# A graph layer's start reordered, and the products of a batch made in one VectorE instruction for 16 tiles

### What is the reference?

```python
h0 = relu(layernorm(x))                         # 3125 x 16
h = silu(edge_attr @ W1 + b1)                   # 100000 x 64
We = (h @ W2 + b2).reshape(-1, 16, 16)
msg = einsum('ei,eio->eo', h0[src], We)
aggr = segment_sum(msg, dst) / max(count, 1)
out = layernorm(aggr + h0 @ root + bias) * ln_w + ln_b
result = x + silu(out + h0)
```

### What was edited?

`products` makes one instruction for 16 tiles in slot 2, and TensorE waits for it once per batch. The one-hots of a batch three ahead are made in slot 1 on VectorE. At the start the order on SyncE, ScalarE, TensorE and VectorE is different: the loads of the indices, the one-hots of batches 1 and 2, the span lists, the root product and the load of the destinations stand elsewhere. GpSimd has one wait more, on the products of the batch whose buffer it writes. The batches of width 11 (the last three) select 10 tiles and gather 6, in place of 9 and 7.

```diff
@@ -43,7 +43,7 @@
     return SPANS[r]
 
 
-PICKS_OF = {2: (11, 11), 3: (11, 10), 4: (10, 10), 5: (10, 10), 6: (10, 10), 7: (10, 10), 8: (10, 9), 9: (9, 9), 10: (9, 9), 11: (9, 9)}
+PICKS_OF = {2: (11, 11), 3: (11, 10), 4: (10, 10), 5: (10, 10), 6: (10, 10), 7: (10, 10), 8: (10, 9), 9: (9, 9), 10: (9, 9), 11: (10, 10)}
 PICKS = [PICKS_OF[span_of(n // PER_ROUND)][n % PER_ROUND] for n in range(NB)]
 PICK_ROW = max(PICKS) * P
 PER_PICK_BANK = 2
@@ -354,12 +354,13 @@
             sp.wait_ge(s_row, 1)
             load_picks(1)
             load_features(1)
-            sp.wait_ge(s_rel, 2)
+            sp.wait_ge(s_hots, 2)
             load_picks(2)
             for c in range(2, EAB):
                 load_features(c)
+            load_picks(PIXB)
+            sp.wait_ge(s_spanw, 2)
             sp.dma_start(more_table.rearrange("(r k) -> r k", k=HALF), span_more[:, :]).then_inc(s_spand, 16)
-            load_picks(PIXB)
             sp.wait_ge(s_spand, 16)
             sp.dma_start(mores[:, :], more_table.rearrange("(a k) -> a k", a=1)).then_inc(s_span, 16)
             for n in range(PIXB, NB):
@@ -396,6 +397,7 @@
                 if n >= MXB:
 
                     pool.wait_ge(s_further, (n - MXB) // PER_ROUND + 1)
+                    pool.wait_ge(s_prod, n - MXB + 1)
                 for t in range(fetched(n)):
                     at = FETCH_AT[n] + t
                     pool.indirect_dma_start(
@@ -473,26 +475,24 @@
                                      scale=-1.0 / SCALE).then_inc(s_hots1, 1)
 
             hidden(0)
-            act.dma_start(dst_sb[:, :], dst_edge).then_inc(s_dst, 16)
             act.wait_ge(s_xT, CH)
             full = WINS * C // P
             rest = WINS * C - full * P
             nc.scalar.activation(xT[:, 0:full, :], pT[:, 0:full * P].rearrange("p (k n) -> p k n", n=P), ACT.Copy)
             nc.scalar.activation(xT[0:rest, full, :], pT[0:rest, full * P:(full + 1) * P], ACT.Copy).then_inc(s_xTc, 1)
+            act.wait_ge(s_row, 1)
+            act.dma_start(dst_sb[:, :], dst_edge).then_inc(s_dst, 16)
             act.dma_start(root_diag[:, :], root_rows).then_inc(s_rootd, 16)
             act.wait_ge(s_small, 2)
+            distances(1)
+            hots(1)
             hidden(1)
             for k, part in enumerate((slice(0, FIRST), slice(FIRST, NT))):
                 act.wait_ge(s_rel, k + 1)
                 nc.scalar.activation(nodes[:, part], base[k][0:1, :], ACT.Copy).then_inc(s_nodes, 1)
-            distances(1)
-            hots(1)
             act.dma_start(w2_cols[:, :, :], w2_rows).then_inc(s_w2, 16)
             act.dma_start(row_params[:, :, :], rows).then_inc(s_par, 16)
             act.dma_start(close[:, :], close_rows).then_inc(s_par, 16)
-            act.wait_ge(s_root, CH)
-            nc.scalar.activation(root_part[:, :, :], pT[:, 0:WINS * C].rearrange("p (w c) -> p w c", c=C),
-                                 ACT.Copy).then_inc(s_rootc, 1)
             distances(2)
             hots(2)
             nc.scalar.activation(acc[1][:, :], one[:, :].to_broadcast([P, ACC]), ACT.Copy, scale=0.0).then_inc(s_zero, 1)
@@ -504,7 +504,11 @@
                     if n + 2 < NB:
                         if j == 0:
                             hidden(n + 2)
-                    if n == 0 and j == 2:
+                    if n == 0 and j == 0:
+                        act.wait_ge(s_root, CH)
+                        nc.scalar.activation(root_part[:, :, :], pT[:, 0:WINS * C].rearrange("p (w c) -> p w c", c=C),
+                                             ACT.Copy).then_inc(s_rootc, 1)
+                    if n == 0 and j == 4:
                         act.wait_ge(s_total, 1)
                         nc.scalar.activation(totals[:, :], zps[0:1, 0:NH], ACT.Copy).then_inc(s_totals, 1)
                     if n + 3 < NB:
@@ -580,9 +584,7 @@
                 g = SUM_AT[n] + i
                 if t == 0:
                     pe.wait_ge(s_h, n + 1)
-                    pe.wait_ge(s_prod, 2 * n + 1)
-                if t == HALF:
-                    pe.wait_ge(s_prod, 2 * n + 2)
+                    pe.wait_ge(s_prod, n + 1)
                 if t == first and g < SUMB:
 
                     pe.wait_ge(s_nodes, 2 - g)
@@ -675,10 +677,6 @@
                     hidden(1)
             for j in range(len(pick_banks(1))):
                 pick(1, j)
-            pe.wait_ge(s_xTc, 1)
-            pe.wait_ge(s_rootd, 16)
-            for k in range(CH):
-                root(k)
             for n in range(NB):
                 if n == NB - 1:
                     messages(NR - 2)
@@ -688,7 +686,12 @@
                             hidden(n + 2)
                     if n + AHEAD < NB:
                         pick(n + AHEAD, j)
-                    if n == 0 and j == 1:
+                    if n == 0 and j == 0:
+                        pe.wait_ge(s_xTc, 1)
+                        pe.wait_ge(s_rootd, 16)
+                        for k in range(CH):
+                            root(k)
+                    if n == 0 and j == 3:
                         pe.wait_ge(s_rootc, 1)
                         pe.wait_ge(s_spanw, 3)
                         nc.tensor.matmul(zps[0:1, 0:NH], span_total[:, :], ident[0:NH, 0:NH], start=True, stop=True).then_inc(s_total, 1)
@@ -834,25 +837,19 @@
                 nc.vector.tensor_tensor(one_hot(n).rearrange("p (t d) -> p t d", d=w), columns, nodes_of,
                                         ALU.is_equal).then_inc(s_oh, 1)
 
-            def products(n, a):
+            def products(n):
 
                 w = span_of(n // PER_ROUND)
-                of = slice(a * HALF, (a + 1) * HALF)
-                if a == 0:
-                    if n >= RB:
-
-                        dve.wait_ge(s_sum, SUM_AT[n - RB + 1])
-                    dve.wait_ge(s_oh, n + 1)
-                    dve.wait_ge(s_gath[n % MXB], 16 * fetches_of_buffer(n))
-                dve.wait_ge(s_sel, PICK_AT[n] + picks_needed(n, of.stop))
-                node = mx[:, n % MXB * TB + of.start:n % MXB * TB + of.stop, :].rearrange("p t (c a) -> p t c a", a=1)
-                column = one_hot(n).rearrange("p (t a d) -> p t a d", a=1, d=w)[:, of, :, :]
-                nc.vector.tensor_tensor(product(n)[:, of, :, :], node.to_broadcast([P, HALF, C, w]),
-                                        column.to_broadcast([P, HALF, C, w]), ALU.mult).then_inc(s_prod, 1)
-
-            def picks_needed(n, stop):
-
-                return sum(1 for first, _ in pick_banks(n) if first < stop)
+                if n >= RB:
+
+                    dve.wait_ge(s_sum, SUM_AT[n - RB + 1])
+                dve.wait_ge(s_oh, n + 1)
+                dve.wait_ge(s_gath[n % MXB], 16 * fetches_of_buffer(n))
+                dve.wait_ge(s_sel, PICK_AT[n + 1])
+                node = mx[:, n % MXB * TB:(n % MXB + 1) * TB, :].rearrange("p t (c a) -> p t c a", a=1)
+                column = one_hot(n).rearrange("p (t a d) -> p t a d", a=1, d=w)
+                nc.vector.tensor_tensor(product(n)[:, :, :, :], node.to_broadcast([P, TB, C, w]),
+                                        column.to_broadcast([P, TB, C, w]), ALU.mult).then_inc(s_prod, 1)
 
             node = [dve.alloc_register(f"node{i}") for i in range(HALF)]
             late = [dve.alloc_register(f"late_node{i}") for i in range(LATE)]
@@ -931,7 +928,6 @@
             nc.vector.tensor_copy(iota[:, :], iota_i[:, :]).then_inc(s_iotaf, 1)
             hots(0)
             select(0, 0)
-            spans()
             dve.wait_ge(s_iotaf, 1)
             dve.wait_ge(s_dst, 16)
             dve.wait_ge(s_base, 1)
@@ -943,12 +939,15 @@
                 if j == 1:
                     dve.wait_ge(s_base, 2)
                     nc.vector.tensor_tensor(rel[:, FIRST:NT], dst_sb[:, FIRST:NT], base[1], ALU.subtract).then_inc(s_rel, 1)
-            hots(1)
+                if j == 2:
+                    hots(1)
             for j in range(len(pick_banks(1))):
                 select(1, j)
-            products(0, 0)
-            hots(2)
-            products(0, 1)
+                if j == 2:
+                    products(0)
+                if j == 3:
+                    spans()
+                    hots(2)
 
             def folds_in(n):
 
@@ -971,13 +970,12 @@
                         one_hots(n + 1)
                     if n + AHEAD < NB:
                         select(n + AHEAD, j)
-                    for a, at in enumerate((1, 3)):
-                        if n + 1 < NB and j == at:
-                            products(n + 1, a)
+                    if n + 1 < NB and j == 2:
+                        products(n + 1)
                     if n == NB - 3 and j < LATE // HALF // 2 or n == NB - 2 and j < LATE // HALF - LATE // HALF // 2:
                         i = HALF * (j if n == NB - 3 else j + LATE // HALF // 2)
                         dve.reg_load(late[i:i + HALF], nodes[0:1, NT - LATE + i:NT - LATE + i + HALF])
-                    if j == 2 and n + 3 < NB:
```

(1 more changed line is left out.)

### What did one profiled run look like?

The page is one execution under the profiler, slowest core; times in us unless marked ns, Lnnn a source line. Parts: engine busy times, 40 slices in busy tenths (PEclk is TensorE's granted clock), DMA queues, the critical chain, the costliest instruction groups (busy, mean ns, idle before and its releaser), DMA issues.

```text
span 468.0 us, 13617 instructions
## 1 busy us (share of the span) xinstructions
PE 435.9 (93%) x4875; PEld 386.7 (83%) x4875; DVE 372.1 (80%) x1302; ACT 285.6 (61%) x371; POOL 320.4 (68%) x310
## 2 busy tenths in 40 slices
PE   2477999999999999999999999999999999999892
PEld 2356999999999999899988988989989889897582
DVE  6554767988888988898788788879788788787786
ACT  5036675676675776767666766656667666564412
POOL 1577777777777777777777777787787787872000
PEclk9988999999999999999999999999999999999995
DMA  4646444344453343434342343233233323000000
GB/s 146 189 129 171 123 109 123 93 121 118 93 133 106 90 134 79 128 74 126 77 109 80 82 106 75 75 98 75 70 88 84 58 58 59 6 7 4 2 2 18
DMA packets 28489, 41.15 MB, mean 88 GB/s; under 512 B 7769, under 2 KB 13892, under 8 KB 28410
## 3 DMA queue, kind: packets, MB, share of 16 engines
q1 hardware_dynamic: 17668, 36.69, 26.4%
q0 software_dynamic: 9568, 2.47, 6.9%
q10 hardware_dynamic: 1174, 0.96, 0.8%
HBM read 39.40 MB, written 0.69 MB: 86 GB/s over the span
## 4 chain that ended last, share of the span: by engine, by line
PE 86%; DVE 7%; issue 3%; DMA 2%; DVEq 1%; SPq 0%; ACT 0%
PE picked L572 39%; PE sums L593 27%; PE hps L552 11%; PE zps L614 7%; DVE acc L874 2%; DMA pix<-pick_table 2%; PE picked L716 1%; DVE acc L1002 1%; DVEq L866 1%; DMA prod<-pick_src 1%; PE sums L673 0%; DVE prod L850 0%; DVE hot L810 0%; DVE mx L823 0%; PE hps L716 0%
## 5 line engine op out<-in xcount | busy, mean ns | idle before, releaser
L401 POOL DMA_INDIRECT mx<-x_table,src_sb x299 | 319.2, 1067 | 103.9 <-issue 89.0
L572 PE MATMUL picked<-pick_hi,hot 128*128 128x208 f16 x970 | 195.9, 257 | 12.1 <-DVE hot L814 6.8
L572 PE MATMUL picked<-pick_lo,hot 128*128 128x208 f16 x970 | 195.3, 256 | 0.0
L593 PE MATMUL sums<-prod,hid 128*65 128x32 f32 (+9 forms) x1568 | 179.8, 252 | 0.2
L823 DVE TENSOR_REDUCE mx<-picked 128x32 f32<-128x416 f32 (+1 forms) x254 | 143.8, 567 | 38.2 <-PE picked L572 35.6
L593 PEld LDWEIGHTS sums<-prod,hid 128*65 128x65 f32 x1568 | 151.6, 138 | 4.1 <-issue 1.8
L444 ACT ACTIVATE s_sb<-sums 65x480 f32<-65x480 f32 (+6 forms) x180 | 95.5, 538 | 79.8 <-PE sums L593 77.0
L874 DVE TENSOR_TENSOR acc<-z_sb,acc 128x2 f32 (+9 forms) x784 | 109.8, 165 | 25.9 <-issue 7.5
L572 PEld LDWEIGHTS picked<-pick_hi,hot 128*128 128x128 f16 x970 | 97.1, 100 | 36.3 <-issue 34.3
L572 PEld LDWEIGHTS picked<-pick_lo,hot 128*128 128x128 f16 x970 | 96.0, 99 | 2.0 <-issue 0.3
L850 DVE TENSOR_TENSOR prod<-mx,within 128x256 f32<-128x256 f32 (+9 forms) x98 | 93.9, 958 | 0.0
(11 more groups left out here) (95 smaller groups left out, 94.4 us busy)
## 6 DMA issues: line engine op xcount, KB each, us to landing
pix<-pick_table SPq DMA_DIRECT2D x26, 320.0 KB
pix<-pick_table SPq DMA_DIRECT2D x26, 287.5 KB
mx<-x_table,src_sb POOLq DMA_INDIRECT x299
pix<-pick_table SPq DMA_DIRECT2D x14, 288.0 KB
pix<-pick_table SPq DMA_DIRECT2D x14, 258.8 KB
ea<-edge_t SPq DMA_DIRECT2D x48, 66.0 KB
pix<-pick_table SPq DMA_DIRECT2D x9, 352.0 KB
pix<-pick_table SPq DMA_DIRECT2D x9, 316.2 KB
```

The lines of the kernel that those rows point to most:

```text
L401: pool.indirect_dma_start(out=mx[:, n % MXB * TB + t, :], out_offset=None, in_=x_table, in_offset=bass.IndirectOffsetOnAxis(ap=src_sb[:, a ...
L572: last = nc.tensor.matmul(to, hot[n % HOTB][:, c, at:at + P], part[:, c, :, :], start=(c == 0 and part is pick_hi), stop=(c == 1 and part ...
L593: last = nc.tensor.matmul(sums[g % SUMB][0:HX, (t - first) * cols:(t - first + 1) * cols], hid[:, n % HB * TB + t, :], product(n)[:, t, :, ...
```

### What were the times without the change?

| | before |
|---|---|
| median of 3 runs | 470.36 us (469.04 to 470.9) |
| the profiled execution's own time | 470.36 us |
| its span in the profile | 468.0 us |
| TensorE busy | 435.9 us, 93% |
| VectorE busy | 372.1 us, 80% |
| ScalarE busy | 285.6 us, 61% |
| GpSimd busy | 320.4 us, 68% |
| mean granted TensorE clock | 0.979 |

### Did it help?

Change in run time: +0.42%.

| | before | after |
|---|---|---|
| median time | 470.27 us (6 runs) | 471.96 us (6 runs, 471.45 to 473.28) |
| ratio | | 1.0042, interval 1.0024 to 1.0061 |
| the profiled execution's own time, its span | 470.36, 468.0 us | 473.28, 471.4 us |
| GpSimd's gathers, busy | 319.2 us in 299 | 327.5 us in 296 |
| VectorE's products, busy | 93.9 us in 98 | 86.7 us in 49 |

A forecast was written before the change was run, and what follows sets the result against it. TensorE was taken as the limit from about 50 us on. Gains of 5.8 and 1.6 us at the start less 1.1 us for extra tiles gave -6.3 us, 464.1 us; predicted 464.5 us, range 460.5 to 469.5.

The forecast's parts named there:

- The gain at the start: Start of the kernel: one-hots made earlier let batch 2's selections begin at 35.9 us in place of 42.72, 5.8 us gained.
- The 1.6 us: Start, behind TensorE's second gap before batch 2: no half clock would follow there, a further 1.6 us gained.
- the sum: Whole kernel: start gains of 5.8 and 1.6 us less 1.1 us for extra selected tiles, -6.3 us, giving 464.1 us.
- The step that failed: Edge loop: product instructions are off TensorE's path, so merging two per batch saves VectorE some time, the span almost nothing.
- The lead of the gathers: Last batches: gathers end some 7 to 9 us before their product, and three gathers fewer keep that sufficient.
- The strongest way to a slower end: Some 25 wide batches: 3.1 us products delay maxima, TensorE waits for banks, 0.4 us each, about 474 us; slower overall 0.12.
- The picks, 1.1 us: Last three batches: each selects one more tile on TensorE, 3 x 0.355 = 1.1 us lost.

### Why was the prediction wrong?

**The gain at the start: right in its mechanism, with some luck in its size.** The forecast put the selections of batch 2 at 35.9 us in place of 42.72 and the gain at 5.8 us for the earlier start and 1.6 us for a half clock that would no longer follow, 7.4 us. They stand at 35.31 us, the clock stays full in that place, and batch 3 comes 7.8 us earlier. The 1.6 us did not hold in every execution. TensorE still waited about 1.5 us ahead of these selections, and in two of six profiled kernels with the new start the granted clock behind the wait was low all the same (0.50 from 36 to 42 us in one, 0.64 and 0.51 from 34 to 38 in the other). In the six the mark of batch 3 stood between 42.5 and 46.5 us, against 51.6 before. With the new start and the new picks but the old two products the kernel took 463.37 us, ratio 0.9883 (interval 0.9825 to 0.9941), close to the 464.1 us of the sum. That closeness is in part chance: in its trace the start gained 9.1 us and 1.9 were lost behind batch 48.

**The step that failed: the two products are off the path, so their merging "should save VectorE some time and the span almost nothing".** That holds for TensorE's chain up to where the gathers' lead ends, and leaves out GpSimd and the last batch. The main cause of the measured outcome is the merged product. As the only edit of the old kernel it made it 1.3% slower (474.37 us, ratio 1.0128, interval 1.0072 to 1.0183); in the changed kernel, setting its two halves back into their two slots brought 471.96 us (ratio 1.0042) down to 463.37 us (ratio 0.9883). Of the 10.1 us between the profiled spans of these two, 6.0 lie between batches 39 and 48 and 2.8 behind batch 48; 1.3 lie ahead of batch 3, within the spread of the start. The merged product costs in two places.

First, through the gathers. A gather that starts under a running product ends 0.81 to 0.83 us after the product does. With two products of up to 1.6 us the 299 gathers took 38 us beyond 0.94 us each; with one of up to 3.1 us, 49 us in 296. The same work cut into two instructions back to back in the same slot took 26 us, so the length of one instruction bounds what a gather can lose. The gathers run without a pause from 15 us on, and no wait of another engine shows it while they are ahead.

The Trainium skill has the mechanism, in "SBUF — State Buffer", Who interferes with whom: a VectorE instruction with two SBUF inputs contends with a GpSimd instruction that reads SBUF, and the one that comes second is blocked until the first is done. By that rule a product of both rows and one-hots from SBUF would stop an indirect gather, which reads its indices there. The traces agree where the product comes first: a gather that started 0.49 us into a product of 2.56 us took 2.88 us in place of 0.94. They do not where the gather comes first: a product that began 0.75 us into a gather of 0.94 us took its usual 2.56 us. There the measurement decides. The same section infers that such an instruction leaves the writing of descriptors alone. The gathers were held even so, and no run here tells whether by the reading of their indices or by the writing of their descriptors.

**The lead of the gathers, "some 7 to 9 us", was taken as enough.** It was read rightly for the last four batches before (6.8 to 9.3 us), but it had to pay for two things at once: TensorE came 7.8 us earlier and the gathers came late by up to 11 us more. The last gather of batch 38 ended 17.5 us ahead of its product before and 2.8 us after, and rows need a further 1.6 to 4.8 us to land. Six products waited 13.2 us in all, and the batches from 39 to 48 took 91.3 us in place of 84.7. Of this, 4.3 us went in one batch: its product waited 4.7 us for rows, TensorE stood 2.38 us for the product and then ran for some 4 us at a granted clock of 0.54 to 0.61. With the halves two slots apart the waits of products were 2.7 us at most and cost TensorE nothing (85.3 us). With the halves back to back, where no product waited, these batches took 85.3 us too with the same picks: 6 of the 6.5 us are the gathers. The three gathers fewer did not help any batch before batch 46, of batches 0 to 48. Eleven fewer, with 3.9 us more for TensorE, took the waits away and came to 468.94 us.

**Second, the tail, which the sum did not have at all.** The two products of the last batch stood in slots 1 and 3 of the batch before it, so TensorE could start on the first eight tiles. In one piece in slot 2 the product ends at 439.98 us. TensorE waits 3.36 us with 16 tiles still to do, and these take 7.00 us in place of 5.60, at a granted clock of 0.58 and 0.57 at first. From the last hidden activation to the joining of the accumulators it took 35.8 us in place of 31.9; part of the delay is not seen there, as VectorE's last additions already set the end of this stretch before. The same stretch took 34.7 us with eleven gathers fewer and 34.9 with the halves back to back, so about 1 us goes with the late gathers; 33.4 with only the last batch's halves in their old slots; and 32.1 with all of them there. The last difference is a longer wait of TensorE for VectorE's last additions (1.65 us against 0.32); the one-hots stood in another slot too, and the two were not tried apart. The remaining 0.7 us of the 4.6 lost behind batch 48 is in the closing part, which took 17.7 to 19.8 us in these kernels; that was not pursued.

**The strongest way to a slower end was named with the wrong mechanism.** It had VectorE's maxima late and TensorE waiting for banks. The weight loads of the selections waited for maxima 2.3 us in the whole loop, 0.5 us at most at a time, and with the product as long as ever but gathers fewer the kernel was not at 474 us or above but at 468.94.

**The picks, 1.1 us, were near enough.** With the new picks and no wait for gathers the batches from 39 to 48 took 0.5 us more than before; the third extra tile lies behind that mark.

### What carries over to other kernels?

Before two VectorE instructions are merged, look at GpSimd's timeline: if its gathers grow longer under them, the length of one instruction bounds what a gather can lose, and two short ones back to back cost it less than one long one or two in separate places. An engine that runs without a pause and waits for nobody has a lead that any gain upstream will spend; measure that lead batch by batch before counting a gain at the start. The last round of a pipeline is a path of its own: a product that may come late in the middle may not at the end, where a finer cut lets the next engine begin.

### What did the runs show of the hardware?

- An indirect gather of 128 rows takes 0.94 us and 0.30 us of issue. Started under a VectorE product with both inputs in SBUF, it ends 0.81 to 0.83 us after it: so did 42 of the 46 that started under a product after the change, and the longest took 3.78 us. The other four started within 0.04 us of the product's start or end. A product that begins under a running gather does not delay it and is not delayed: with the product 0.75 us into the gather, the gather takes 0.94 us and the product its usual 2.56.
- Behind a wait of 1.5 us at the start TensorE's granted clock was sometimes low and sometimes full in kernels with the same order of the start (0.50 from 36 to 42 us, and 1.00). What decides it was not found.
- Rows of a gather landed late while the indices were being loaded. For batch 39 after the change the last gather ended at 339.8 us and its product was released at 344.6. Index loads had been issued at 338.2, and the DMA engines were busy for a share of 0.62 and 0.76:

```profile
339.00:341.00 2.00, 2.00 (x22) 1.98 (x20) 0.59 (x1) 1.62 (x2) 1.70 (x2) 1.00 0.62 135
341.00:343.00 2.00, 1.88 (x18) 1.58 (x16) 0.00 (x0) 0.95 (x2) 1.39 (x3) 1.00 0.76 176
343.00:345.00 2.00, 1.88 (x16) 1.26 (x16) 0.40 (x1) 1.22 (x3) 1.49 (x2) 1.00 0.14 12
```

  That the loads cause it was not tried.
- Behind the wait of 3.36 us at the tail TensorE ran mostly at the 1.2 GHz level (granted 0.58 and 0.57, which mixes in some time at full clock):

```profile
440.00:442.00 2.00, 1.91 (x8) 1.57 (x9) 1.34 (x10) 0.47 (x1) 0.00 (x0) 0.58 0.00 0
442.00:444.00 2.00, 2.00 (x9) 1.62 (x8) 0.37 (x3) 0.79 (x2) 0.00 (x0) 0.57 0.00 0
```
